# One attention block with routed experts on one core: the order of scores and turns in the slots that also hold expert tiles

## The chip, the core and the metric

The kernel runs on one core of a Trainium2 chip. The core has five engines with instruction streams of their own: TensorE (PE, with its weight loads shown apart as PEld), VectorE (DVE), ScalarE (ACT), GpSimd (POOL) and SyncE (SP, which only issues transfers here). They wait for one another by semaphores. The metric is the device time of one execution in microseconds (us), as the median of several runs.

## The reference

The input is 64 sequences of 64 tokens with 128 channels, and a second set of the same size as context. The computation is one decoder layer: causal self attention with 16 heads of width 8, residual and layer norm; cross attention onto the context, residual and layer norm; a mixture of 8 experts of width 512, of which every token takes the two that its router scores highest; residual and a last layer norm. All sums and weights are in 32-bit floats.

```
x = layernorm(x + attn(x, x, causal))
x = layernorm(x + attn(x, context))
w = softmax(x @ rw + rb);  top two, renormalised by a softmax of the two
y = sum over the two of  gelu(x @ w1[e] + b1[e]) @ w2[e] + b2[e]
x = layernorm(x + y)
```

## The kernel before

**Units and slots.** The 4096 tokens are 16 blocks of 256. A block has two halves of 128 tokens, and each half goes once through self attention and, two blocks later, once through cross attention: 64 units of 128 tokens. All five engines run through the same list of slots (numbers -5 to 100), and each engine has its own hand-written order of work in a slot. A unit enters in slot g and its steps are spread over the slots that follow. In slot g the engines do the following, where g-1 stands for the unit that entered one slot earlier, and so on:

- PE: `scores_T` of unit g-1 (keys by queries, L1515 to L1537), `scores` of unit g (queries by keys, L1495 to L1513), `turn_o` of unit g-3 (its normalised outputs, L1560) and `turn_y` of unit g-5 (its normalised rows, L1573). The last two together are `turn_both`. Then the first expert tile of the slot, if there is one: `turn_tile` for the next tile (L1612), `up` of this tile (L1630 and L1634). Then the router's scores `logits` (L1587) for some units, `weigh` of unit g-2 (probabilities by values, L1552), `out_proj` of unit g-3 (L1568), `down` of the tile before (L1645 and L1648). Then the projections or turns that prepare a later block (L1479, L1489, L1493). A second expert tile, where a slot has two, comes last.
- ACT: `both_turned` copies the two turned tiles out of PSUM (L906 for the outputs, L915 or L920 for the rows). `exps` takes the exponential of unit g-1 twice (L894 in 32 bits, L897 in 16 bits). `tile_step` copies the next turned expert tile (L939), takes the gelu of this tile (L946) and copies the output of the tile before (L954). Then come the copies that prepare a later block (L866, L873, L885, L934). The exponential and the gelu need different tables, and ACT loads a table each time it changes from one to the other (ACT_TABLE_LOAD).
- DVE: low parts of the prepared block, the norm of unit g-4 (L1147), the row maxima of unit g (L1100) and their diagonal form (L1105), low parts of the probabilities (L1093), the outputs of unit g-2 (L1114, L1119), the residual and its statistics, and the routing of a chunk of tokens in a few slots.
- POOL: scatters and gathers of expert rows, part of the low parts of the probabilities, and small steps of the norms.

**Expert tiles.** The tokens are routed in five chunks. Once a chunk is routed and its rows are scattered, its tiles (128 rows of one expert each) run in the slots that follow, one or two to a slot while attention lasts. The first tiles are in slot 33. Slots 33 to 76 have one or two tiles each beside attention; slots 51 and 67 also close a chunk. Attention ends before slot 77 (`ATTENTION_END`), and the tiles that are left run up to four to a slot after it.

**One shared bank.** The turned outputs, the turned rows, the turned expert tile and the result of `down` all lie in one bank of PSUM (`TURN`, L447). Before PE writes to it again, `turn_free` waits until ACT has copied what PE put there last:

```
def turn_free():
    if turned:
        pe.wait_ge(*turned[-1])
```

`turn_both`, `turn_tile` and `down` each call it and then note their own copy in `turned`. So `turn_tile` waits for the copies of `both_turned` when those are the last noted, and `turn_both` waits for the copy of the last expert output.

**Two orders.** `turns_late(slot)` decides, for PE and ACT alike, whether the turns and their copies come behind the scores and the exponentials of the slot or ahead of them. In the kernel before they come behind in slots -5 to 32, which hold no tiles, and ahead of them from slot 33 on.

Of the kernel before, what the change touches and what calls it, by code (L numbers as in the profile page):

```python
# [138 lines left out]
def last_cross(c):  # L139
    return 4 * (FIRST_BLK[c] + CHUNK[c] - 1 + LAG) + 3  # L140
# [5 lines left out]
ATTENTION_END = last_cross(CHUNKS - 1) + 6  # L146
# [78 lines left out]
def tiles_in(slot):  # L225
    return [Tile(m) for m in range(NMOE) if TILE_SLOT[m] == slot]


def turns_late(slot):

    return not tiles_in(slot) and chunk_closes(slot) is None and slot < ATTENTION_END


def chunk_opens(slot):
# [4 lines left out]
def chunk_closes(slot):  # L239

    return next((c for c in range(DENSE) if TILE_SLOT[FIRST_TILE[c] + TILES_OF[c] - 1] == slot - 1), None)
# [74 lines left out]
def build(nc, x, ctx_in, cst, w, out):  # L316
# [17 lines left out]
    with st:  # L334
# [523 lines left out]
        def _(act):  # L858
# [124 lines left out]
            def slot(g):  # L983
# [14 lines left out]
                if not turns_late(g):  # L998
                    both_turned(g)
# [4 lines left out]
                if turns_late(g):  # L1004
                    both_turned(g)
# [410 lines left out]
        def _(pe):  # L1416
# [275 lines left out]
            def slot(g):  # L1692
# [10 lines left out]
                if not turns_late(g):  # L1703
                    turn_both(g)
# [103 lines left out]
```

## Time and profile before

| what | value |
| --- | --- |
| median of 3 runs | 783.73 us (779.12 to 784.22) |
| the profiled execution | 778.71 us |
| its span, first to last instruction | 776.9 us |
| mean granted PE clock | 0.901 of full |
| PE busy | 582.8 us (75%) |
| DVE busy | 489.1 us (63%) |
| ACT busy | 452.1 us (58%) |
| POOL busy | 370.7 us (48%) |

A share is busy time over the whole span, which runs through stages of different kinds: attention alone, attention with expert tiles, expert tiles alone, and the last norms. Time that ACT spends in table loads counts as busy. In the timelines each row gives the start in us, how long the row lasts, the engine, the line and operation with its tiles, how many instructions are merged in it, and in brackets how long the engine had been idle before it and whose work ended that.

### The profile page before, as it was taken

Reading aid. Unit: us, or ns where it says so; the run is one execution under the profiler, and the core shown is the slowest. Engines: PE = TensorE matmul, PEld = TensorE weight load, DVE = VectorE, ACT = ScalarE, POOL = GpSimd, SP = SyncE. Lnnn points to the kernel's source line nnn. Section 1 sums busy time; section 2 is a strip of 40 time slices with the busy share of each in tenths; the row PEclk is TensorE's granted clock in tenths of the full one; section 3 lists DMA queues with packets and bytes.
Section 4 is the critical chain, followed back from the end, with each engine's and each line's share of the span. In section 5 each row is a group of like instructions: output and inputs, shape, how many; then the busy total and the mean of one; then the engine's idle time right before and its main releaser. Section 6 shows DMA issues by size and latency. Waiting matters only on the chain. (4 is left out here: it accounts for less than half of the span.)

```text
span 776.9 us, 21266 instructions
## 1 busy us (share of the span) xinstructions
PE 582.8 (75%) x7870; PEld 463.6 (60%) x7870; DVE 489.1 (63%) x1337; ACT 452.1 (58%) x824; POOL 370.7 (48%) x576
## 2 busy tenths in 40 slices
PE   2666777587677889878988988688777776888970
PEld 1344555455445577756776766577566666777970
DVE  4465999759978677787875778865334741121163
ACT  1224645435434599977997889688467654344310
POOL 7132243414367434427753664587247566540350
PEclk9986989869987899998999999799999889899995
DMA  4462575733234455544755666446555457788720
GB/s 105 118 180 63 160 216 162 259 95 110 69 89 138 143 177 152 173 134 134 227 148 167 188 175 188 129 151 191 155 156 184 157 176 223 246 275 262 237 84 20
DMA packets 141413, 124.64 MB, mean 160 GB/s; under 512 B 12224, under 2 KB 123600, under 8 KB 141312
## 3 DMA queue, kind: packets, MB, share of 16 engines
q1 hardware_dynamic: 134496, 113.06, 48.4%
q0 software_dynamic: 4368, 9.05, 4.1%
q8 instruction: 64, 1.05, 0.6%
q10 hardware_dynamic: 2448, 1.18, 0.5%
q14 instruction: 37, 0.30, 0.1%
HBM read 86.81 MB, written 38.54 MB: 161 GB/s over the span
## 5 line engine op out<-in xcount | busy, mean ns | idle before, releaser
L1100 DVE TENSOR_REDUCE row_max<-bank 128x16 bf16<-128x1024 f32 x64 | 78.2, 1222 | 55.2 <-PE bank L1512 54.3
L1648 PE MATMUL bank<-w_in,w_hl 128*128 128x128 f32 x704 | 102.9, 292 | 0.0
L781 POOL TENSOR_TENSOR prob_lo<-probT,prob_hi 128x384 f16<-128x384 f32 x64 | 69.2, 1081 | 70.3 <-ACT prob_hi L897 69.9
L1648 PEld LDWEIGHTS bank<-w_in,w_hl 128*128 128x128 f32 x704 | 90.4, 201 | 0.3
L894 ACT ACTIVATE probT<-bank 128x1024 f32<-128x1024 f32 x64 | 65.6, 1024 | 41.5 <-PE bank L1536 40.7
L767 POOL TENSOR_TENSOR veps<-mv,eps 128x1 f32<-128x1 f32 x64 | 14.2, 222 | 139.8 <-DVE mv L1138 139.8
L804 POOL DMA_INDIRECT w_hl<-ys,pos x60 | 59.8, 996 | 39.3 <-DMA ys<-w_hl 22.2
L1634 PE MATMUL bank<-xT,w_in 128*128 128x128 f16 x1056 | 76.7, 225 | 0.0
L1093 DVE TENSOR_TENSOR prob_lo<-probT,prob_hi 128x640 f16<-128x640 f32 x64 | 60.4, 944 | 24.9 <-ACT prob_hi L897 24.9
L946 ACT ACTIVATE w_hl<-bank 128x512 f32<-128x512 f32 x88 | 52.6, 597 | 36.8 <-PE bank L1634 36.2
L790 POOL DMA_INDIRECT xs<-x_hl,pos x60 | 62.9, 1049 | 17.8 <-issue 17.8
L1634 PEld LDWEIGHTS bank<-xT,w_in 128*128 128x128 f16 x1056 | 66.1, 101 | 0.0
L1560 PE MATMUL bank<-consts,o_n 128*128 128x64 f32 x256 | 45.6, 305 | 26.8 <-DVE o_n L1119 17.0
L897 ACT ACTIVATE prob_hi<-bank 128x1024 f16<-128x1024 f32 x64 | 65.1, 1018 | 0.0
L1536 PEld LDWEIGHTS bank<-q_st,k_all 128*64 128x64 f16 x2048 | 42.2, 122 | 34.1 <-issue 34.1
L755 POOL TENSOR_TENSOR yg<-yn,ln_g 128x128 f32<-128x128 f32 x64 | 29.5, 460 | 67.7 <-DVE yn L1147 67.6
L1560 PEld LDWEIGHTS bank<-consts,o_n 128*128 128x128 f32 x256 | 36.8, 208 | 40.8 <-issue 17.4
L1524 PE MATMUL bank<-max_diag,consts_bf 128*128 128x512 bf16 x128 | 45.7, 442 | 19.0 <-DVE max_diag L1105 18.9
L1105 DVE TENSOR_TENSOR max_diag<-consts_bf,row_max 128x1024 bf16<-128x1024 bf16 x64 | 54.8, 856 | 2.2
L946 ACT ACT_TABLE_LOAD x41 | 52.6, 1283 | 0.7
L1536 PE MATMUL bank<-q_st,k_all 128*64 128x64 f16 x2048 | 49.6, 207 | 0.0
L1552 PE MATMUL bank<-v_hi,prob_hi 128*128 128x36 f16 x512 | 46.4, 181 | 2.3 <-POOL prob_lo L781 2.3
(173 smaller groups left out, 1521.1 us busy)
## 6 DMA issues: line engine op xcount, KB each, us to landing
w_in<-w_scr SPq DMA_DIRECT2D x96, 512.0 KB, 3.6
q_scr<-q_hl SPq DMA_DIRECT2D x64, 128.0 KB, 2.2
k_scr<-k_hl SPq DMA_DIRECT2D x64, 128.0 KB
q_st<-q_scr SPq DMA_DIRECT2D x32, 256.0 KB, 3.9
k_all<-k_scr SPq DMA_DIRECT2D x128, 64.0 KB, 2.1
xs_tile<-xs SPq DMA_DIRECT2D x42, 128.0 KB, 3.8
ys<-w_hl SPq DMA_DIRECT2D x42, 128.0 KB, 2.1
xs<-xs_tile SPq DMA_DIRECT2D x3, 1472.0 KB, 6.8
```

The source lines that it names most:

```text
L781: pool.tensor_tensor(p_lo[u.buf][:, h, :], probT[u.buf][:, h, :], p_hi[u.buf][:, h, :], ALU.subtract).then_inc(lo_second[u.kind], 1)
L790: pool.indirect_dma_start(xs[c], bass.IndirectOffsetOnAxis(pos[c][:, k, t:t + 1], 0), x2_hl[:, n, :], None).then_inc(scattered[c], 16)
L804: pool.indirect_dma_start(got[f % 2][:, t, k, :], None, ys[c], bass.IndirectOffsetOnAxis(pos[c][:, k, n:n + 1], 0)).then_inc(got_in[f % 2] ...
L894: act.activation(probT[u.buf][:, :, :].rearrange("p h q -> p (h q)"), bank[:, KEYS:KEYS + 2, :].rearrange("p a n -> p (a n)"), ACT.Exp, sc ...
L897: act.activation(p_hi[u.buf][:, :, :].rearrange("p h q -> p (h q)"), bank[:, KEYS:KEYS + 2, :].rearrange("p a n -> p (a n)"), ACT.Exp, sca ...
L946: act.activation(hid[x.par][:, :, :].rearrange("p c t -> p (c t)"), expert_h(x), ACT.Gelu, scale=1 / W1_SCALE).then_inc(h_done, 1)
L1093: dve.tensor_tensor(p_lo[u.buf][:, h, :], probT[u.buf][:, h, :], p_hi[u.buf][:, h, :], ALU.subtract).then_inc(lo_first[u.kind], 1)
L1100: dve.reduce_max(row_max[u.buf][:, :], bank[:, SC:SC + 2, :].rearrange("p a (h k) -> p (a h) k", k=S), AX.X).then_inc(max_done[a], 1)
L1536: last = pe.matmul(bank[64 * h:64 * h + 64, KEYS + n, 64 * hh:64 * hh + 64], k[:, gg, j, c:c + 64], q[:, gg, c:c + 64], start=False, stop= ...
L1560: last = pe.matmul(turned_o[:, 64 * b:64 * b + 64], o_n[u.buf][:, b, :, :, :].rearrange("p c a d -> p (c a d)"), consts[:, C_DELTA:C_TRI], ...
L1634: last = pe.matmul(v[:, c * P:(c + 1) * P], w1_t[x.wb][:, i, c * P:(c + 1) * P], xT[x.par][:, j * P:(j + 1) * P], start=False, stop=True, ...
L1648: last = pe.matmul(expert_y(x), hid[x.par][:, c, :], w2_t[x.wb][:, c, :], start=False, stop=c == FC - 1, skip_group_check=True)
```

## The change

One condition is taken out of `turns_late`. In every slot before the end of attention that doesn't close a chunk, PE now makes `scores_T` and `scores` first and `turn_both` behind them, and ACT takes `exps` first and `both_turned` behind them. The orders of DVE, POOL and SP stay as they are, and so does every instruction. 42 slots change their order: 33 to 76 without 51 and 67. In 34 of them (33 to 64 without 51, and 68, 71 and 72) there is a unit whose exponentials are taken.

```
 def turns_late(slot):

-    return not tiles_in(slot) and chunk_closes(slot) is None and slot < ATTENTION_END
+    return chunk_closes(slot) is None and slot < ATTENTION_END
```

## Rows read from the trace of the kernel before

**Rows 1.** By stretch: length, PE, PEld, DVE, ACT, POOL busy (count), PE clock, DMA share, GB/s.

```profile
273.00:334.00 61.00, 54.46 (x867) 43.37 (x866) 47.83 (x118) 58.24 (x98) 27.27 (x44) 1.00 0.57 167
...
350.00:354.00 4.00, 0.83 (x6) 0.67 (x5) 3.84 (x10) 1.65 (x6) 3.30 (x4) 0.86 0.76 232
354.00:358.00 4.00, 4.00 (x43) 2.19 (x45) 1.98 (x7) 2.87 (x5) 3.10 (x6) 0.50 0.29 92
```

**Rows 2.** Groups of ACT by line, 273 to 334 us: count, busy us, mean ns, idle before.

```profile
L946 ACT ACT_TABLE_LOAD x8 | 10.3, 1283 | 0.1
```

**Rows 3.** Timeline of ACT from slot 38 to 39.

```profile
303.47 1.03 ACT L894 ACTIVATE probT<-bank 128x1024 f32<-128x1024 f32 x1
...
305.29 0.39 ACT L939 ACTIVATE xT<-bank 128x256 f16<-128x256 f16 x1
305.70 1.28 ACT L946 ACT_TABLE_LOAD   x1
...
307.49 0.27 ACT L954 ACTIVATE w_hl<-bank 128x128 f32<-128x128 f32 x1
307.91 0.47 ACT L873 ACTIVATE q_hl<-bank,bq 128x256 f16<-128x256 f32 x1
...
309.06 0.28 ACT L906 ACTIVATE oT<-bank 128x128 f32<-128x128 f32 x1
309.24 0.45 ACT L920 ACTIVATE x_tile<-bank,ln_bc,ln_gc 128x128 f32<-128x128 f32 x1
...
311.00 1.02 ACT L894 ACTIVATE probT<-bank 128x1024 f32<-128x1024 f32 x1
```

**Rows 4.** Timeline of PE in the same slots.

```profile
303.37 0.28 PE L1612 MATMUL bank<-ident_f,xs_tile 128*128 128x128 f16 x2
...
305.83 0.22 PE L1645 MATMUL bank<-b_all,chosen_biases 128*128 128x128 f16 x1 [0.36 <-ACT xT L939]
305.88 1.11 PE L1648 MATMUL bank<-w_in,w_hl 128*128 128x128 f32 x8
306.83 0.60 PE L1489 MATMUL bank<-x1T,wq 128*128 128x256 f32 x2
307.26 0.61 PE L1493 MATMUL bank<-wv,inT 128*128 128x128 f32 x4
307.81 0.66 PE L1560 MATMUL bank<-consts,o_n 128*128 128x64 f32 x4
308.31 0.28 PE L1573 MATMUL bank<-consts,yn 128*128 128x128 f32 x1
308.42 0.61 PE L1524 MATMUL bank<-max_diag,consts_bf 128*128 128x512 bf16 x2
308.97 0.69 PE L1536 MATMUL bank<-q_st,k_all 128*64 128x64 f16 x32
309.49 0.61 PE L1512 MATMUL bank<-k_all,q_st 128*64 128x256 f16 x8
```

**Rows 5.** Waits of 264 to 600 us: who for whom, total us, times, longest.

```profile
PE bank L1560 <- DVE o_n L1119: 11.8, 8, 3.2
PE bank L1560 <- ACT w_hl L954: 6.9, 16, 0.8
PE bank L1612 <- ACT x_tile L920: 0.7, 2, 0.5
...
ACT w_hl L954 <- PE bank L1648: 18.9, 19, 2.3
ACT oT L906 <- PE bank L1573: 17.0, 16, 3.0
```

**Rows 6.** Timeline: ACT behind two tiles, PE in a routing slot and at a lower clock.

```profile
458.39 0.28 ACT L906 ACTIVATE oT<-bank 128x128 f32<-128x128 f32 x1 [0.86 <-PE bank L1573]
...
353.76 1.09 PE L1560 MATMUL bank<-consts,o_n 128*128 128x64 f32 x4 [3.17 <-DVE o_n L1119]
410.80 1.93 PE L1648 MATMUL bank<-w_in,w_hl 128*128 128x128 f32 x8
```

## The prediction

> **What bounds the kernel now.** The page's shares come first: PE 75% of the span, DVE 63%, ACT 58%. They average over stages, and all that the change touches lies in one stage, the slots with attention and expert tiles together. So I read the busy time by stretch. From 273 to 334 us ACT is busy for 58.24 of 61.00 us, more than PE with 54.46 [rows 1], and the stretch holds eight gelu loads, one per slot [rows 2]: 7.63 us per slot, of which ACT works 7.28. What the reader is to see is that ACT, not PE, sets the pace here.
>
> The timeline of ACT shows why [rows 3]. From one exponential (303.47) to the next (311.00) there are 7.53 us: two exponentials, the copy of the next tile at 305.29, the gelu's table load, the gelu, the copy of an expert output at 307.49, copies for a later block, the two copies of `both_turned` at 309.06 and 309.24, and a load back. Hardly a gap is in it. PE beside it [rows 4] is ahead of ACT, and waits for it once (0.36 us before `down`).
>
> The waits come next [rows 5]. PE loses 11.8 us before the turns to DVE's outputs and 6.9 us to the copy of an expert output. ACT loses 17.0 us to the turns and 18.9 us to `down`. The tile's turn (L1612) hardly waits for the copies of the turned rows: 0.7 us in all.
>
> **What the change removes.** PE no longer stands before a turn when it could make scores; that is the 11.8 and 6.9 us of PE and the 17.0 us of ACT. ACT had its 0.86 us wait mostly behind a slot with two tiles, one such row standing for the pattern [rows 6]. No instruction goes and none comes; table loads stay as many.
>
> **What it adds: a loop between ACT and PE.** In the code the tile's turn needs the last noted copy of the shared bank. Before, that copy ran under the scores. Now ACT makes it behind two exponentials. I work one slot, that of [rows 3, 4]; E is the start of its exponentials.
>
> The copies can start where the tile's copy started, 305.29 - 303.47 = 1.82 behind E. The second begins 0.18 later and lasts 0.45: E + 2.45. PE needs 0.15 us to see a copy (305.29 + 0.39 to 305.83), so the tile's turn starts at T = E + 2.60. Could PE be there later anyway? From the start of `scores_T` its work to the end of its turns is 308.42 to 309.49, then 0.61 for the scores and 0.50 + 0.28 for the turns, 2.5 us. The exponentials start 0.55 + 0.69 = 1.24 us into that, so PE is ready 1.2 us behind E and waits.
>
> ACT then waits too. The turn lasts 0.28 and is seen 0.04 later (307.26 + 0.61 to 307.91), so the tile's copy starts at T + 0.32: 0.47 us idle. From that copy to the copy of an expert output ACT takes 307.49 - 305.29 = 2.20, so it is there at T + 2.52. But PE does `up`, `weigh` and `out_proj` only after the tile's turn: 305.83 - 0.36 - 303.37 = 2.10 to `down`, then 0.05 + 1.11. `down` ends at T + 3.26: 0.78 us more idle. The projections that follow end at T + 4.14 (L1489 0.95 behind L1648, then 0.43 and 0.61), and ACT, done with its copy at T + 3.57, waits another 0.6, of which 0.15 is there already. The copies for the later block take 309.06 - 307.91 = 1.15, the load with its start 311.00 - 309.69 = 1.31. The next exponentials start at T + 6.64 = E + 9.24, where they started at 7.53. PE's next `scores_T` ends at T + 5.3, under that load, and asks nothing more.
>
> For the stage I go by ACT's work of 7.28 per slot. To it come 0.47 + 0.78, and 0 to 0.6 by what is prepared in the slot, in place of the 0.35 of idle time there is: +0.9 to +1.5 per slot. I take 1.4, as three of four slots prepare by projections.
>
> The bank is where a rule of the Trainium skill (Perfetto Trace Analysis, Optimizing Tensor Performance) speaks: independent matmul groups should rotate through PSUM banks, so that the copying out of one overlaps the matmuls of the next. The trace before does not bear it out at this place, since L1612 lost 0.7 us there; by that row alone the tile's turn would go on waiting for nothing, which is the first rival below, and by the rule it waits as worked out above.
>
> **The sum.**
> - 18 slots with one tile and a neighbour of the same kind: 18 x 1.4 = 25.2 us.
> - 7 slots with two tiles: the 0.86 us behind them goes, 7 x (1.4 - 0.86) = 3.8.
> - Two routing episodes (slots 42 to 44 and 57 to 59): PE waited up to 3.17 us for DVE there [rows 6]. Scores go under that wait, but the turns still need DVE's outputs, both copies now wait for the turns on ACT, and the tile's turn gains about 1 us: an estimate of -1.5 each, -3.
> - The other reordered slots with scores (the two ends, and 68, 71, 72): 0 to 4, say +2.
> - PE's clock. PE has to wait 2.7 us in the worked slot (T + 6.5 to the next T). Between 350 and 354 us, with PE busy for 0.83 of 4 us, the clock fell, and from 354 to 358 it was granted at 0.50, the 1.2 GHz level [rows 1]. L1648 then takes 1.93 for 1.11 and the turn 1.09 for 0.66 [rows 4, 6], 1.7 times. On the 4.14 us of PE work on the loop that is some 2.5 us per slot. Between no slot and a third of 31 slots (0 to 26 us) I take one in twelve, +6, since the neighbouring gaps of this stage are filled.
>
> Sum +34 us. The profiled execution took 778.7 us, so 812.7; its median stands 5 us higher, and the two would give 813 to 818. I forecast 815. All engines share the slots, so nothing behind this stage gives it back: the next chunk's tiles wait for its slots.
>
> **Rivals.**
> - *Faster.* The loop does not close, and the engines only lose waits. Of PE's 11.8 + 6.9 and ACT's 17.0 us, which partly lie beside each other, about 19 us go: 764. It decides at one point: ACT's copies must be done when PE is through with scores and turns. By [rows 3, 4] they come 1.25 us after. For it speaks that DVE's outputs can be late too, so that PE would wait anyway. The Trainium skill (Perfetto Trace Analysis, Optimization Strategy) says to look for the gaps on the most-contended engine and make what they depend on start sooner; with PE's 75% that counsels this change, but in this stretch ACT is busier.
> - *No change.* The loop closes but costs only the handoff: 31 x 0.47 = 14.6 us against 17.0 + 1 of removed waits, 775 to 787. It needs `down` at T + 2.52 or before, where the rows give 3.26.
> - *Slower still, by the clock.* The clock falls in a third of the slots: 815 + 20 = 835. The gap of 2.7 us speaks for it, the full clock of 273 to 334 against it, where PE was 89% busy.
>
> That the change does nothing is excluded for slots with exponentials, as both engines obey their written order.
>
> **Chances.** The forecast (800 to 825) 0.62, the clock rival 0.16, no change 0.10, faster 0.12. Runs of this kernel differ by some 0.6%, so 1% (8 us) is about what can be told from none. Faster by over 1%: 0.12; within: 0.10; slower: 0.78. The range runs from 786, the upper half of the no-change case, to 840, which takes in the clock rival and most of its bound.
>
> **What would show it.** ACT's exponentials in slots 34 to 41 about 9 us apart, not 7.6. ACT idle about 0.5 us before the tile's copy (L939), released by L1612, and 0.8 us before L954, released by L1648, in nearly every slot. PE idle 1.2 to 2.7 us before L1612, released by L915 or L920, and its waits before L1560 nearly gone. ACT busy below 85% of 273 to 334. A lower clock there would name the third rival. The forecast is wrong if L1612 doesn't wait for ACT, or if L954 starts as soon as the gelu is done.

## The result, and the profile after

The changed kernel takes 831.59 us in the median (825.79 to 836.28, 4 runs) against 781.42 of the kernel before measured with it: a ratio of 1.0631, interval 1.0588 to 1.0674. It is slower by 50 us. The profiled execution took 836.28 us, the longest of the four, with a span of 834.5 us where the kernel before had 776.9.

First the busy time by stretch in the profile of the changed kernel, with the columns of [rows 1]. The first stretch is the eight slots from 34 to 41, from one start of exponentials to the next; the second goes from slot 34 to slot 64.

```profile
271.63:354.87 83.24, 65.70 (x874) 55.05 (x871) 49.25 (x115) 58.90 (x98) 25.54 (x45) 0.84 0.43 127
271.63:580.15 308.52, 241.46 (x3411) 201.77 (x3407) 204.13 (x546) 228.78 (x381) 146.57 (x227) 0.89 0.49 143
```

The second stretch in the kernel before:

```profile
272.97:537.27 264.30, 225.18 (x3420) 180.11 (x3420) 201.03 (x546) 225.55 (x381) 149.66 (x226) 0.95 0.57 166
```

ACT does the same work (58.90 us in eight slots, as the 58.24 of [rows 1]) but needs 83.24 us for it, 10.4 per slot; it is busy 71% of that time and no longer sets the pace. From slot 34 to 64 the kernel loses 44.2 us. Of the other 13 us by which the spans of the two profiled executions differ, 7.5 lie between the exponentials of slots 64 and 72 (61.55 us before, 69.06 after). The clock shows beside the waits: granted 0.89 over the stage, where it was 0.95, and 0.84 in the eight slots, where it was 1.00.

The timeline of ACT in one slot of the changed kernel, which answers to [rows 3]:

```profile
396.50 1.02 ACT L894 ACTIVATE probT<-bank 128x1024 f32<-128x1024 f32 x1
397.42 1.02 ACT L897 ACTIVATE prob_hi<-bank 128x1024 f16<-128x1024 f32 x1
398.32 0.28 ACT L906 ACTIVATE oT<-bank 128x128 f32<-128x128 f32 x1
398.48 0.47 ACT L915 ACTIVATE x1T<-bank,ln_bc,ln_gc 128x128 f32<-128x128 f32 x1
399.40 0.38 ACT L939 ACTIVATE xT<-bank 128x256 f16<-128x256 f16 x1 [0.45 <-PE bank L1612]
399.81 1.28 ACT L946 ACT_TABLE_LOAD   x1
...
402.23 0.28 ACT L954 ACTIVATE w_hl<-bank 128x128 f32<-128x128 f32 x1 [0.53 <-PE bank L1648]
403.11 0.47 ACT L873 ACTIVATE q_hl<-bank,bq 128x256 f16<-128x256 f32 x1 [0.60 <-PE bank L1493]
...
405.56 1.02 ACT L894 ACTIVATE probT<-bank 128x1024 f32<-128x1024 f32 x1
```

And PE beside it, which answers to [rows 4]:

```profile
396.18 0.66 PE L1560 MATMUL bank<-consts,o_n 128*128 128x64 f32 x4
396.68 0.28 PE L1573 MATMUL bank<-consts,yn 128*128 128x128 f32 x1
399.10 0.27 PE L1612 MATMUL bank<-ident_f,xs_tile 128*128 128x128 f16 x2 [2.14 <-ACT x1T L915]
...
401.08 1.11 PE L1648 MATMUL bank<-w_in,w_hl 128*128 128x128 f32 x8
402.03 0.60 PE L1489 MATMUL bank<-x1T,wq 128*128 128x256 f32 x2
```

This slot ran at full clock, and it is the forecast loop: PE is through with its turns at 396.96, waits until ACT has made two exponentials and two copies, and turns the tile at E + 2.60. ACT has three new idle times: 0.45, 0.53 and 0.60 us. The exponentials are 9.06 us apart.

The waits from 264 to 600 us in the changed kernel, with the columns of [rows 5]:

```profile
ACT w_hl L954 <- PE bank L1648: 53.1, 39, 3.0
PE bank L1612 <- ACT x_tile L920: 38.7, 15, 3.6
PE bank L1612 <- ACT x1T L915: 24.9, 16, 2.3
ACT xT L939 <- PE bank L1612: 14.9, 31, 0.6
...
ACT oT L906 <- PE bank L1573: 2.7, 3, 1.0
...
PE bank L1560 <- ACT w_hl L954: 0.4, 1, 0.4
```

What the change was to remove is gone: ACT's 17.0 us before the turned outputs are 2.7, PE's 6.9 and 11.8 us before L1560 are 0.4 and nothing. In their place PE waits 63.6 us, in 31 waits, before the tile's turn (38.7 and 24.9 us), and ACT 53.1 us before the copy of an expert output, 18.9 before.

Most slots were longer than that one. These rows of PE are of slot 35, where the wait was longer:

```profile
284.70 0.27 PE L1612 MATMUL bank<-ident_f,xs_tile 128*128 128x128 f16 x2 [2.87 <-ACT x_tile L920]
...
287.87 0.31 PE L1645 MATMUL bank<-b_all,chosen_biases 128*128 128x128 f16 x1
287.98 1.57 PE L1648 MATMUL bank<-w_in,w_hl 128*128 128x128 f32 x8
289.38 0.60 PE L1489 MATMUL bank<-inT,wk 128*128 128x256 f32 x2
```

Behind 2.87 us of waiting the same eight matmuls take 1.57 us instead of 1.11, and `down` ends 4.85 us after the start of the tile's turn, not 3.09. The slot took 11.14 us, at a mean granted clock of 0.85.

### The profile page after: what moved, and what is told of

Same layout as the page of the kernel before. It is cut to its first block and busy times, and to the rows that moved or that the text cites. A ratio compares the mean times of both kernels' runs of the same rounds, so it can differ in the third digit from the quotient of the medians.

```text
span 834.5 us, 21266 instructions
## 1 busy us (share of the span) xinstructions
PE 612.5 (73%) x7870; PEld 496.5 (59%) x7870; DVE 491.9 (59%) x1337; ACT 455.4 (55%) x824; POOL 367.1 (44%) x576
## 5 line engine op out<-in xcount | busy, mean ns | idle before, releaser
L1648 PE MATMUL bank<-w_in,w_hl 128*128 128x128 f32 x704 | 113.2, 311 | 0.0
L1648 PEld LDWEIGHTS bank<-w_in,w_hl 128*128 128x128 f32 x704 | 100.8, 221 | 1.1
L781 POOL TENSOR_TENSOR prob_lo<-probT,prob_hi 128x384 f16<-128x384 f32 x64 | 66.3, 1036 | 66.4 <-ACT prob_hi L897 65.9
L1612 PE MATMUL bank<-ident_f,xs_tile 128*128 128x128 f16 x176 | 26.2, 235 | 91.3 <-ACT x_tile L920 48.3
L1634 PE MATMUL bank<-xT,w_in 128*128 128x128 f16 x1056 | 89.0, 245 | 0.0
L1634 PEld LDWEIGHTS bank<-xT,w_in 128*128 128x128 f16 x1056 | 77.0, 111 | 0.0
L1612 PEld LDWEIGHTS bank<-ident_f,xs_tile 128*128 128x128 f16 x176 | 13.9, 100 | 101.8 <-issue 89.3
L954 ACT ACTIVATE w_hl<-bank 128x128 f32<-128x128 f32 x88 | 24.4, 277 | 87.1 <-PE bank L1648 87.1
L1114 DVE RECIPROCAL rden<-bank 64x16 f32<-64x16 f32 x128 | 32.2, 251 | 33.9 <-PE bank L1568 33.1
```

Of the source, the lines that this page charges most:

```text
L781: pool.tensor_tensor(p_lo[u.buf][:, h, :], probT[u.buf][:, h, :], p_hi[u.buf][:, h, :], ALU.subtract).then_inc(lo_second[u.kind], 1)
L1634: last = pe.matmul(v[:, c * P:(c + 1) * P], w1_t[x.wb][:, i, c * P:(c + 1) * P], xT[x.par][:, j * P:(j + 1) * P], start=False, stop=True, ...
L1648: last = pe.matmul(expert_y(x), hid[x.par][:, c, :], w2_t[x.wb][:, c, :], start=False, stop=c == FC - 1, skip_group_check=True)
```

## The experiments

Four theories stood against one another: that the loop through the shared bank costs the time; that PE's lower clock does; that the late copies or the position of the turns as such do; that only part of the loop (the handoff) counts.

**Another bank for the tile's turn.** The changed order, with the first tile of a slot turned into a quarter of the bank `ROW`:

```
+        in_row = {t[0].m + 1 for g in range(ATTENTION_END) if (t := tiles_in(g)) and t[0].near(1)}
...
-            return bank[:, ROW if x.tail and x.par else TURN, 2 * P:3 * P].bitcast(f16)
+            return bank[:, ROW if x.tail and x.par or x.m in in_row else TURN, 2 * P:3 * P].bitcast(f16)
...
+                elif x.m in in_row:
+                    row_free(g)
                 else:
                     turn_free()
```

`row_free` in its turn waits for the tile's copy before a block is prepared in that bank.

> The changed order, but the first expert tile of a slot is turned into a quarter of the bank ROW, so its turn waits for that bank's last reader and no longer for ACT's copies of the turned outputs and rows. Loop theory: the waits before L1612 (70 us of PE in the changed kernel, for L915 and L920) go, ACT's waits before L939 and L954 go with them, exponentials come back to some 7.5 us apart at full clock; 770 to 800 us, at least 35 of the 50 us are given back. Rival, that the late copies themselves cost (output projection and what hangs on it start later): the time stays above 815.

779.46 us, ratio 0.998 (0.9946 to 1.0015). All of the loss is given back. In this kernel's waits (264 to 600 us; the tile's turn is L1621, the router's matmul L1594) nothing waits before the tile's turn for the turned rows any more:

```profile
ACT w_hl L956 <- PE bank L1659: 28.6, 34, 3.0
PE bank L1594 <- ACT x_tile L922: 19.5, 15, 1.7
PE bank L1621 <- DVE v_lo L1087: 15.7, 7, 7.4
```

It is not faster than before, though, and the second line says why: the router's matmul reads the copy that now lies behind the exponentials, and stands on PE ahead of `weigh`, `out_proj` and `down`. The third line is a new wait, for DVE as the last reader of the other bank.

**The same bank in the old order**, as a control: the same edit in the kernel before.

> The same other bank for the tile's turn in the kernel before, as a control. In its trace L1612 lost 0.7 us to these copies and 3.2 us to the copy of an expert output; within 5 us of before (776 to 787). If the bank alone were worth much in either order, it would be faster by over 1%.

783.13 us, ratio 1.0017 (0.9981 to 1.0054): no difference. The bank is worth something only in the new order.

**`up` ahead of the tile's turn**, in the changed order:

```
                 for x in tiles[:1]:
+                    if turns_late(g):
+                        up(x)
                     if y := x.near(1):
                         turn_tile(y)
-                    up(x)
+                    if not turns_late(g):
+                        up(x)
```

> The changed order, but in the changed slots PE takes up of this tile ahead of the turn of the next tile, so that about 1 us of its work lies in the wait. Loop theory: down ends 0.9 us earlier behind the exponentials, ACT's wait before L954 (0.53 in a slot at full clock) goes and part of the 0.6 before the preparing copies; 0.7 to 0.9 us in each of 31 slots, 22 to 28 us, and more where the clock comes up: 798 to 812 us. Rival, that the wait of ACT for the turn itself (0.45 per slot) is all that matters: unchanged, 825 to 836.

796.23 us, ratio 1.0199 (1.0134 to 1.0264): 35 us are given back, 2 us more than the expected range allows. The waits of this kernel:

```profile
ACT w_hl L954 <- PE bank L1648: 22.9, 23, 2.3
PE bank L1612 <- ACT x_tile L920: 21.7, 14, 2.2
ACT xT L939 <- PE bank L1612: 19.5, 36, 3.0
PE bank L1612 <- ACT x1T L915: 9.1, 14, 1.4
```

ACT's wait for the turn itself is still there (19.5 us), but that for `down` has fallen from 53.1 to 22.9 us. Part of the 35 us is the clock's: 8 of the 30 slots from 34 to 63 were granted less than full clock here, 16 in the changed kernel. Slots that ran at full clock in both are 0.64 to 0.88 us shorter here (slot 45: 8.76 and 8.12; slot 52: 8.53 and 7.65), more than the 0.45 us of the handoff. So the work behind the wait costs more than the handoff.

**Extra matmuls in the wait.** The changed order, with 24 matmuls ahead of the tile's turn. `keep_busy` makes the four bias matmuls of `up` six times into its bank, and the real round then overwrites them:

```
+                    if turns_late(g) and unit_at(g - 1):
+                        keep_busy(x, 6)
                     if y := x.near(1):
                         turn_tile(y)
```

> The changed order with 24 extra matmuls (six more rounds of the bias matmuls of up, overwritten by the real round; some 1.4 us at full clock) ahead of the turn of the next tile, where PE waits 1.5 to 2.6 us. If a third of the loss is PE's lower clock (granted 0.88 in the stage, 0.95 before), the clock goes to 0.95 or over and the time falls by 10 to 25 us, to 807 to 822. If the clock is only a companion of the waits and costs nothing on the path, the time stays or grows: 830 or more.

803.69 us, ratio 1.0279 (1.0216 to 1.0342): PE does more and the kernel is 28 us faster than the changed one. The eight slots from 34 to 41 in this kernel, with the columns of [rows 1]:

```profile
268.94:341.07 72.13, 65.83 (x1066) 55.52 (x1063) 49.45 (x115) 58.85 (x98) 25.55 (x45) 1.00 0.50 147
```

At full clock they take 9.02 us each, against 7.57 before and 10.41 in the changed kernel. The loop is all still there: ACT's three idle times in slot 37 of this kernel are 0.45, 0.53 and 0.59 us. Where the changed kernel had the full clock too, its slots are as long as these (slot 46: 9.06 in both; slot 52: 8.53 in both), so the extra matmuls cost the loop nothing, and what they change is the clock.

**The extra matmuls in the old order**, as a control, the same edit for the same slots:

> The 24 extra matmuls of the warm run, in the kernel before, ahead of the first tile's turn in the same slots. Control for what they do by themselves: the stage's clock was 0.95 there, so little can be won, and PE has some 0.4 us per slot to spare for 1.4 us of extra work: 780 to 800 us. If the extra matmuls gave 28 us here too, as they did in the changed order, it would come to 753, and the gain in the changed order would not be the cost of its waits.

798.19 us, ratio 1.0198 (1.0144 to 1.0253): they cost 16 us there, in an order that leaves PE little to spare. So what they gave in the changed order comes from the wait that they filled.

**The two halves of the change.** First PE alone in the new order, ACT in the old one (`all_late` is the changed condition, called in PE's slot only):

```
-                if not turns_late(g):
+                if not all_late(g):
                     turn_both(g)
...
-                if turns_late(g):
+                if all_late(g):
                     turn_both(g)
```

> One half of the change: PE makes the scores first and turns behind them in the same 42 slots, while ACT keeps the old order (both copies, then the exponentials). The tile's turn then waits for copies that ACT makes right behind the turns. Loop theory: no exponentials lie in front of the copies, so L1612 waits 0.7 us at most; but ACT's copies and the exponentials behind them now wait for the scores too, some 1.5 us per slot where ACT waited 0.35: 800 to 820 us, with an exponential's start behind the turns as the new wait and nothing to speak of before L1612. Rival, that it is the position of the turns on PE as such that costs: as slow as the whole change, 825 to 836.

820.83 us, ratio 1.0526 (1.0452 to 1.06). The time lies 0.8 us above the expected range and below the rival's; the new wait is the expected one:

```profile
ACT oT L911 <- PE bank L1578: 57.2, 31, 4.2
PE bank L1650 <- ACT xT L944: 37.2, 29, 1.6
...
PE bank L1617 <- ACT x_tile L925: 12.7, 15, 1.3
PE bank L1617 <- ACT x1T L920: 12.1, 15, 0.8
```

ACT waits for turns that come behind the scores, 57.2 us. The clock does not explain the loss: from slot 34 to 64 it was granted 0.97, against 0.95 before. That the tile's turn (L1617 here) would hardly wait was wrong: it waits 24.8 us, some 0.8 each, for copies that begin only when the turns are made.

Then ACT alone in the new order, PE in the old one (the same two lines around `both_turned`):

> The other half: ACT takes the exponentials ahead of the two copies in the same slots, PE keeps the old order (turns, then scores). Loop theory: the copies lie behind the exponentials, so the tile's turn waits for them as in the whole change (L1612 behind L915 or L920, 50 us or more in all), and the time is near that of the whole change, 820 to 840 us. Rival, that both halves are needed: below 800.

840.02 us, ratio 1.076 (1.0695 to 1.0824), as slow as the whole change or a little slower. Its waits before the tile's turn are those of the whole change:

```profile
ACT w_hl L959 <- PE bank L1653: 48.6, 37, 3.0
PE bank L1617 <- ACT x_tile L925: 38.3, 15, 3.8
PE bank L1617 <- ACT x1T L920: 28.2, 16, 2.5
```

It is the exponentials ahead of the copies that close the loop, wherever PE makes its turns. PE's half alone costs 39 us beside a wait that the whole change does not have: ACT's wait for the turned outputs, 57.2 us there, is 2.7 us in the changed kernel.

**A reordered kernel without the wait.** The other bank, and the router's matmul moved behind the output projection in the late slots:

```
-                if v and v.kind == CROSS:
+                if v and v.kind == CROSS and not turns_late(g):
                     logits(v)
...
                 if u := unit_at(g - 3):
                     out_proj(u)
+                if v and v.kind == CROSS and turns_late(g):
+                    logits(v)
```

> The changed order with the tile's turn in the other bank, and the router's matmul (L1587 in the first kernel) behind the weighing and the output projection instead of ahead of them in the changed slots. With the other bank alone PE still waited 19.5 us in 15 slots for the copy of the rows (x_tile), which that matmul reads, and the slots with it took 8.6 us instead of 7.9. If that is what kept the reordered kernel from beating the one before, the wait shrinks to a few us and the time falls by 8 to 15 us, to 765 to 772. Rival, that ACT's own work is the bound there: 777 to 782, unchanged.

764.82 us, ratio 0.9773 (0.9722 to 0.9825): faster than both kernels. The router's matmul waits 3.3 us for the rows, for 19.5 with the bank alone:

```profile
PE bank L1594 <- ACT x_tile L922: 3.3, 3, 1.3
```

With `up` ahead of the tile's turn as well:

> The same with up of this tile ahead of the turn of the next one. With the other bank PE waits for DVE's last reader of that bank in the routing slots (22 us in 9 waits); with up in front some of it is covered: 0 to 6 us below the kernel with the router's matmul moved alone. If those slots are bound by DVE's routing, nothing changes.

763.14 us, ratio 0.9778 (0.9716 to 0.984): no difference from the one without.

**The same two moves in the old order**:

> The order of before in the slots with tiles, with the same two moves as the fastest kernel so far: the tile's turn in the other bank, and the router's matmul behind the output projection where the turns already come late (slots 0 to 32). It separates what the reordering is worth by itself once its wait is gone. The bank was worth nothing in this order (ratio 1.0017), and the router's matmul waited 10 us in 9 slots there: 772 to 778 us. So the reordering would be worth 8 to 14 us in the kernel with 764.8. Rival, that the moves alone make the gain: 762 to 768, and the reordering is worth nothing.

780.44 us, ratio 0.9988 (0.9959 to 1.0016). The two moves are worth nothing here, not even the few us that were expected in slots 0 to 32. The condition is that of the old order, so the router's matmul moves in those slots alone; in the slots with tiles it keeps its place, and its move there was not run in the old order. In the kernel before it waits for nothing from 264 to 600 us, so the move had no wait to take out there. So the gain of 764.82 comes from the reordering, once its waits are taken out. From slot 34 to 64 in the reordered kernel with both moves, with ACT's wait for the turned outputs in that stretch:

```profile
264.77:519.93 255.16, 219.42 (x3411) 181.39 (x3407) 201.74 (x545) 222.91 (x380) 148.50 (x227) 0.96 0.58 172
...
ACT oT L908 <- PE bank L1580: 1.0, 2, 0.9
```

and from slot 34 to 64 in the old order with both moves:

```profile
269.30:535.35 266.05, 221.04 (x3415) 180.55 (x3415) 201.92 (x546) 225.04 (x381) 150.80 (x227) 0.96 0.55 164
...
ACT oT L908 <- PE bank L1580: 9.9, 12, 1.1
```

The reordering saves 10.9 us in that stretch, and 8.9 us go from the wait that the change was to remove. ACT is now busy 87% of the time and was 85%.

## Why the prediction was right, and which term was too small

**What bounds the kernel: right in the stretch that it was read from.** From 273 to 334 us ACT was busy 95% of the time. Over all of slots 34 to 64 it was no busier than PE (225.55 and 225.18 of 264.30 us), so that ACT sets the pace of the whole stage is not shown by its share. Where the reordering takes more idle time from ACT than it adds, the kernel is faster (764.82); where it adds more, it is slower. One reading was short: the tile's turn waited 0.7 us for the copies of L920 and 0.8 us more for those of L915, 1.5 in all; nothing hangs on it.

**The loop: right in place and in size.** The tile's turn was forecast at E + 2.60 and came at E + 2.60; ACT's idle times of 0.47, 0.78 and 0.6 were 0.45, 0.53 and 0.60; the slot forecast at 9.24 us took 9.06. At full clock throughout, the run with extra matmuls gives 9.02 - 7.57 = 1.45 us per slot in the eight slots, for the 1.4 that was taken, and its stage from slot 34 to 64 takes 286.1 us, 21.8 more than before, where the terms of the sum for these slots make 25.2 + 3.8 - 3 = 26. That the shared bank is the cause, and not the order as such, is shown by the other bank, which gives everything back and does nothing in the old order. The rule of the Trainium skill on rotating PSUM banks (Perfetto Trace Analysis, Optimizing Tensor Performance) thus holds in the new order, 831.6 against 779.5 us, and its breach costs nothing in the old one, 780.9 against 783.1 us.

**The clock: the term that was mis-sized.** The sum had +6 us, one slot in twelve at 2.5 us each (its own factor of 1.7 on 4.14 us would have made 2.9). Holding the clock up with extra matmuls gave back 28 us (831.59 - 803.69). From slot 34 to 64 the profiled executions of these two kernels differ by 22.4 us (308.52 and 286.10). Of these, 7.1 lie in slots 42 to 44, 59 and 60, which were below full clock in the kernel before too and took as long there (57.3 us, and 56.8 in the changed kernel). That leaves 15 to 22 us in the stage where the sum had 6.

The count failed more than the price. In the changed kernel's trace 16 of the 30 slots from 34 to 63 were granted less than full clock, in the kernel before 6: ten more, a third of them and not one in twelve. Slots 34 to 40, all seven below full clock (0.70 to 0.85 on average), lost 1.6 us each against the run with extra matmuls (74.3 and 63.2 us), less than 2.5. The reason given for the small share, that the neighbouring gaps are filled, failed: the same gap comes back in every slot.

A third of the slots is what the clock rival had, and a lower clock in slots 34 to 41 was the prediction's own sign for it. So the case that came true is the one that was given a chance of 0.16: the measured time is near that rival's 835, and outside the 800 to 825 that the forecast's own case was given. The stated range of 786 to 840 holds because it was drawn to take in that rival.

**The other rivals.** *Faster* needed the copies to be done before PE is through with its turns; they ended 2.0 us after (398.95 and 396.96). It comes true only when the copies are no longer waited for: two moves, and 764.82. *No change*, with the handoff as the only cost, failed at the point that was named: `down` came at T + 3.09, ACT was there before it, and the run with `up` in front wins more per slot than the handoff costs.

**What stays open.** From the exponentials of slot 72 on, where little is reordered, the profiled executions differ by another 7 us (178.1 and 185.3). In the first 60 of the last 190 us the granted clock was 0.89 before and 0.78 after. The clock alone does not explain it: in the run with extra matmuls it was 0.91 in that stretch, and from slot 72 on that run still took 184.1 us. Nor do the runs show which of the recurring gaps bring the clock down: slot 46 kept the full clock behind 2.14 us.

## What to carry to other kernels

A reorder that fills one engine's wait moves that engine's semaphores too: follow each buffer that the moved instructions share with something behind them, and ask where its reader now stands on its own engine. Here one condition cost 50 us with two waits behind it and gained 16 us without them (764.82 against 780.44), so a slower result does not condemn an order before its new wait is named and taken out. And where a wait on TensorE comes back in every slot, as that of 1.6 us (24.9 in 16) and 2.6 us (38.7 in 15) did here, price it twice, once for itself and once for the clock behind it.

## What the runs showed of the hardware

That waiting on TensorE can cost about as much through the clock as through the wait was not expected at this size: 24 matmuls of no use per slot made the changed kernel 28 us faster and the kernel before 16 us slower. In slot 46 PE was idle for 2.14 us ahead of the tile's turn, the slot was granted 1.00, and L1648 took 1.11 us; in slot 35 it was idle for 2.87 us, the slot was granted 0.85, and L1648 took 1.57. In the eight slots from 34 to 41 the granted clock was 1.00 with PE busy for 65.83 of 72.13 us in the run with extra matmuls, and 0.84 with PE busy for 65.70 of 83.24 us in the changed kernel.
